# Ternary steps spread over a stage, a row tile of 87 rows, halves in the first normalisation, and last statistics by TensorE

## The diff under test

- The third row tile has 87 rows and no longer overlaps the second. The first normalisation of block 0 computes the shift of tile t between the two halves of the statistics of tile t+1, and tiles 1 and 2 are scaled in halves of the columns.
- One more ternary step stands in the v stage. In the ck stage nine follow, two in row block 0, three in block 1 and four in block 2 (before: none, two and eight).
- The copies for f8 of block 0 (`x3`) are done at steps 12 to 14 of cr, not 12 to 15.
- In f8, `DIRECT` (VectorE adds, not an accumulating DMA) also holds the last three units of block 1; squares and folds of the last pairs and the steps of layer norm 10 come sooner.
- The last statistics (layer norm 11): the last two chunks and their squares go into the sums as products of their own; the folds end with pair 6.

```diff
...
 XP = 344
 HEAD = 4
 EARLY = 12
-ROWS = (0, 128, 215)
+ROWS = (0, 128, 256)
+NROW = (128, 128, W + 1 - 256)
 FIRST = 3
 ABS = 5
 BEGIN = ((0, 0, 1, 7, 8, 10), (0, 0, 0, 0, 1, 3), (0, 0, 0, 0, 1, 3))
...
     def f8_tile(i):
         return (dif if i % 4 < 2 else tmp)[:, i % 2, :]
 
-    DIRECT = [16 * 2 + s for s in range(SL - 3, SL)]
-
-    MATH_AT = {(2, 0): 7, (12, 0): 8, (6, 1): 9, (5, 2): 10}
+    DIRECT = [16 * b + s for b in (1, 2) for s in range(SL - 3, SL)]
+
+    MATH_AT = {(2, 0): 7, (12, 0): 8, (6, 1): 9, (4, 2): 10}
     Z3_AT = {(4, 0): (7, 0), (6, 0): (7, 1), (8, 0): (7, 2), (10, 0): (7, 3),
              (13, 0): (8, 0), (15, 0): (8, 1), (1, 1): (8, 2), (3, 1): (8, 3),
              (9, 1): (9, 0), (11, 1): (9, 1), (13, 1): (9, 2), (15, 1): (9, 3),
-             (7, 2): (10, 0), (9, 2): (10, 1), (11, 2): (10, 2), (13, 2): (10, 3)}
+             (4, 2): (10, 0), (6, 2): (10, 1), (8, 2): (10, 2), (10, 2): (10, 3)}
 
     def wait_f8(e, s, b):
         i = 16 * b + s
         if i in DIRECT:
             e.wait_ge(s_x5, DIRECT.index(i) + 1)
         else:
-            e.wait_ge(s_fa[i % 4], 16 * (i // 4 + 1))
+            e.wait_ge(s_fa[i % 4], 16 * len([k for k in range(i % 4, i + 1, 4) if k not in DIRECT]))
 
     def wait_cv(e, s, b):
         if s < SL - TAIL:
...
             i = TAIL * b + s - SL + TAIL
             e.wait_ge(s_ca[i % 2], 16 * (i // 2 + 1))
 
+    CK_TERN = [(10, 0), (13, 0), (6, 1), (10, 1), (14, 1), (2, 2), (6, 2), (10, 2), (14, 2)]
     Z2_AT = [(15, 0), (1, 1), (4, 1), (8, 1)]
+    X3_AT = [range(0, 4), range(4, 10), range(10, 16), ()]
+
     CVS = [key for key in ORDER if key[0] == "cv"]
 
     def sync_prog(e):
...
         for t in range(3):
             for h in range(2):
                 e.dma_start(out=row(0, t)[:, 1024 * h:1024 * h + 1024],
-                            in_=xr[ROWS[t]:ROWS[t] + 128, 1024 * h:1024 * h + 1024]).then_inc(s_xr0[t][h], 16)
+                            in_=xr[ROWS[t]:ROWS[t] + NROW[t], 1024 * h:1024 * h + 1024]).then_inc(s_xr0[t][h], 16)
         for b in (1, 2):
             if b == 1:
                 e.wait_ge(s_w[SLOT[1]], 16)
...
         def tern_load(t):
             if t >= 2:
                 e.wait_ge(s_tern, t - 1)
-            if t == 6:
-                e.wait_ge(s_mm, U[("ck", 8, 0)] + 1)
+            if t == 7:
+                e.wait_ge(s_mm, U[("ck", 0, 0)] + 1)
             j = tern_buffer(t)
             e.dma_start(out=ff_dst(j), in_=half(t)).then_inc(s_ff[j], 16)
 
...
             e.dma_start(out=x4(b, 4 * g, 4), in_=x1s[b, :, 4 * g:4 * g + 4, :],
                         accum_op=ALU.add).then_inc(s_xa[b][g], 16)
 
+        e.memset(mean[:, :, :], 0.0).then_inc(s_gm, 1)
+        e.memset(var[:, :, :], 0.0).then_inc(s_gm, 1)
         e.memset(ident[:, :], 0.0).then_inc(s_id, 1)
         e.wait_ge(s_id, 1)
         e.affine_select(out=ident[:, :], in_=ident[:, :], pattern=[[-1, 128]], compare_op=ALU.not_equal,
...
         def lift(b, c):
             i = CH * b + c
             if c == 0:
-                e.wait_ge(s_za, 2 + b)
-                e.wait_ge(s_zd, 1 + 2 * b)
+                e.wait_ge(s_za, 3 + b if b else 2)
+                e.wait_ge(s_zd, 2 + 2 * b if b else 1)
+            if i == 8:
+                e.wait_ge(s_za, 3)
+                e.wait_ge(s_zd, 2)
             if i >= 2:
                 e.wait_ge(s_y1, i - 1)
             for t in range(3):
-                tr = e.transpose(ps[6 + i % 2][:, ROWS[t]:ROWS[t] + 128],
-                                 row(b, t)[:, 128 * c:128 * c + 128], ident[:, :])
+                tr = e.transpose(ps[6 + i % 2][:, ROWS[t]:ROWS[t] + NROW[t]],
+                                 row(b, t)[:, 128 * c:128 * c + 128], ident[0:NROW[t], 0:NROW[t]])
             tr.then_inc(s_lift, 1)
 
         def ln_stats(n):
...
             e.wait_ge(s_sf, 2 * (n - 3) + 2)
             e.matmul(ps[P_SQ][:, c0:343], ones[:, :], S2[S_SET[n]][:, 0, c0:343],
                      start=True, stop=True).then_inc(s_st, 1)
+
+        def last_stats():
+            f = FOLD[(11, 7)]
+            e.wait_ge(s_ab, 8)
+            for i in range(2):
+                wait_f8(e, SL - 2 + i, 2)
+                e.matmul(ps[P_SUM][:, 1:343], ones[:, :], x4c(2, SL - 2 + i)[:, 1:343],
+                         start=(i == 0), stop=False)
+            e.wait_ge(s_sf, 17)
+            e.matmul(ps[P_SUM][:, 1:343], ones[:, :], S[S_SET[11]][:, 0, 1:343],
+                     start=False, stop=True).then_inc(s_st, 1)
+            for i in range(2):
+                e.wait_ge(s_sq, SQI[(11, 7)] + 1 + i)
+                e.matmul(ps[P_SQ][:, 1:343], ones[:, :], sqt[:, f % 2, i, 1:343],
+                         start=(i == 0), stop=False)
+            e.wait_ge(s_sf, 18)
+            e.matmul(ps[P_SQ][:, 1:343], ones[:, :], S2[S_SET[11]][:, 0, 1:343],
+                     start=False, stop=True).then_inc(s_st, 1)
 
         def unit_begin(w, s, b):
             key = (w, s, b)
...
             e.wait_ge(s_xr[b][t], 16)
             if q:
                 e.wait_ge(s_sum, q)
-            e.activation(junk[:, :], row(b, t), AF.Copy, scale=_f32(1.0 / D),
-                         accum_out=mean[:, b, t:t + 1]).then_inc(s_sum, 1)
+            nr = NROW[t]
+            e.activation(junk[0:nr, :], row(b, t), AF.Copy, scale=_f32(1.0 / D),
+                         accum_out=mean[0:nr, b, t:t + 1]).then_inc(s_sum, 1)
             e.wait_ge(s_sum, q + 1)
-            e.activation(junk[:, :], row(b, t), AF.Square, scale=_f32(D ** -0.5),
-                         accum_out=var[:, b, t:t + 1]).then_inc(s_sum, 1)
-
-        def z1(b, t):
+            e.activation(junk[0:nr, :], row(b, t), AF.Square, scale=_f32(D ** -0.5),
+                         accum_out=var[0:nr, b, t:t + 1]).then_inc(s_sum, 1)
+
+        def z1(b, t, c0=0, c1_=D):
             e.wait_ge(s_nmr, 1 + t if b == 0 else 3 + b)
-            e.activation(row(b, t), row(b, t), AF.Identity, bias=nmr[:, b, t:t + 1],
+            e.activation(row(b, t)[:, c0:c1_], row(b, t)[:, c0:c1_], AF.Identity, bias=nmr[:, b, t:t + 1],
                          scale=rstd[:, b, t:t + 1]).then_inc(s_za, 1)
 
         def y1(b, c):
...
         e.wait_ge(s_ones, 1)
         e.activation(warm[:, 0:1], ones[:, 0:1], AF.Ln)
         rsqrt1(0, 0, 1)
+        z1(0, 0)
         rsqrt1(0, 1, 2)
-        z1(0, 0)
+        z1(0, 1, 0, D // 2)
         rsqrt1(0, 2, 3)
-        z1(0, 1)
+        z1(0, 1, D // 2, D)
         e.wait_ge(s_vec, 16)
         e.wait_ge(s_ones, 2)
-        e.wait_ge(s_gm, 2)
+        e.wait_ge(s_gm, 4)
         for b in range(3):
             for c in range(CH):
                 y1(b, c)
...
                 if b == 1 and s == SL - TAIL + 2:
                     math_rstd(6)
                 if b == 2:
-                    for k in range(4 * (s - SL + TAIL), 4 * (s - SL + TAIL + 1)):
+                    for k in X3_AT[s - SL + TAIL]:
                         x3(0, k)
             square3(b, SL - 1)
-        for k in range(4 * TAIL, 16):
-            x3(0, k)
-
         def square5(b, s):
             lo = lo_of("f8", b)
             square(9 + b, s // 2, x4(b, s - 1, 2)[:, :, 1 + lo:343], ("f8", s, b))
...
         for b in range(3):
             for s in range(SL):
                 evict("f8", s, b)
-                if s % 2 and s + b > 1:
+                if b and s == SL - 2:
+                    square5(b, s - 1)
+                elif (s, b) == (SL - 1, 1):
+                    square5(b, s)
+                elif s % 2 and s + b > 1 and (s, b) not in ((SL - 1, 2), (1, 2)):
                     square5(*((b, s - 2) if s > 1 else (b - 1, SL - 1)))
-                if (s, b) == (SL - 1, 2):
-                    square5(b, s)
                 if (s, b) in MATH_AT:
                     math(MATH_AT[(s, b)])
                 if b == 0 and 5 <= s < 13:
...
                 if b == 1 and 1 <= s < 9:
                     x3(2, 2 * s - 2)
                     x3(2, 2 * s - 1)
+        f = FOLD[(11, 7)]
+        e.wait_ge(s_fQ, f - 1)
+        for i in range(2):
+            wait_f8(e, SL - 2 + i, 2)
+            e.activation(sqt[:, f % 2, i, 1:343], x4c(2, SL - 2 + i)[:, 1:343], AF.Square).then_inc(s_sq, 1)
         math(11)
 
     def vector_prog(e):
...
             shift_rows(n, q, src, size)
 
         def bn1(t):
+            nr = NROW[t]
             for h in range(2):
                 e.wait_ge(s_xr0[t][h], 16)
                 for q in (2 * h, 2 * h + 1):
-                    e.bn_stats(out=bnst[:, t, q, :], in_=row(0, t)[:, 512 * q:512 * q + 512]).then_inc(s_bs, 1)
+                    e.bn_stats(out=bnst[0:nr, t, q, :],
+                               in_=row(0, t)[:, 512 * q:512 * q + 512]).then_inc(s_bs, 1)
+                if t and h == 0:
+                    nmr0(t - 1)
             e.wait_ge(s_bs, 4 * t + 4)
-            e.bn_aggr(out=mv[:, t, :], in_=bnst[:, t, :, :]).then_inc(s_mv, 1)
```

(59 more changed lines are left out.)

## The computation

```python
h = _layernorm(x, ln1_g, ln1_b)
hp = _shift(h)
xr = tm_mu_r * h + (1.0 - tm_mu_r) * hp          # xk, xv alike
r = sigmoid(einsum('btc,dc->btd', xr, tm_Wr))
k = einsum('btc,dc->btd', xk, tm_Wk)
v = einsum('btc,dc->btd', xv, tm_Wv)
ek = exp(tm_u + k)
x = x + einsum('btc,dc->btd', r * (ek * v / (ek + 1e-08)), tm_Wout)
h2 = _layernorm(x, ln2_g, ln2_b)                 # xr2, xk2 mixed with the shift
r2 = sigmoid(einsum('btc,dc->btd', xr2, cm_Wr))
k2 = square(relu(einsum('btc,dc->btd', xk2, cm_Wk)))
x = x + r2 * einsum('btc,dc->btd', k2, cm_Wv)
# around it
x = _layernorm(x_in + x)
scale = mean(abs(weight))
w_t = clip(round(weight / (scale + 1e-10)), -1.0, 1.0)
x = _layernorm(x + (einsum('bsi,oi->bso', x, w_t * scale) + bias))
```

## Baseline

| what | value |
|---|---|
| median time of 3 runs | 1027.52 us |
| the profiled execution: its time, and the span of its slowest core | 1032.32 us, 1030.8 us |
| spans of the 8 cores | 1020.0 to 1030.8 us |
| TensorE (PE) busy | 943.6 us, 92% |
| VectorE (DVE) busy | 569.6 us, 55% |
| DVE busy in 450 to 590 us | 116.06 of 140 us |
| one ternary step on DVE | 759 ns + 1340 ns |
| PE products of one unit | 16 x about 0.144 us at full clock |
| from 645 to 663 us | PE busy 2.71 us, granted clock 0.59, DMA share 1.04 |
| from 663 to 680 us | PE busy 17.00 us, granted clock 0.93, 110 products |

### Profiler output for the unedited kernel

One profiled execution on the slowest core, in us unless ns is written; L12 is line 12 of the kernel. 1 busy time (PEld: TensorE's weight loads), 2 busy tenths in 40 slices (PEclk: granted clock), 3 DMA queues, 4 the chain that ended last, 5 costly groups with the idle time before them and its releaser, 6 DMA issues.

```text
span 1030.8 us, 18682 instructions; the slowest of 8 cores (1020.0 to 1030.8 us)
## 1 busy us (share of the span) xinstructions
PE 943.6 (92%) x6326; PEld 629.6 (61%) x6326; DVE 569.6 (55%) x805; ACT 359.2 (35%) x661; POOL 228.0 (22%) x310
## 2 busy tenths in 40 slices
PE   1798799999999999999999989499999999999991
PEld 0465566666666666666666656266666666566660
DVE  4999941111213303459897883234565547588687
ACT  3867411344421120122427642111111114476440
POOL 2632420000000002000245543101120112333320
PEclk9799999999999999999999999699999999999995
DMA  8980146999966789944995059998999962654763
GB/s 188 219 210 2 21 61 114 223 241 228 260 123 116 137 190 135 201 178 167 190 205 114 1 124 199 236 224 177 234 230 236 201 127 35 185 81 70 185 150 131
DMA packets 49916, 163.64 MB, mean 159 GB/s; under 512 B 5536, under 2 KB 17056, under 8 KB 49056
## 3 DMA queue, kind: packets, MB, share of 16 engines
q0 software_dynamic: 27216, 81.34, 46.6%
q1 hardware_dynamic: 17424, 55.75, 18.0%
q10 hardware_dynamic: 5184, 25.36, 7.1%
HBM read 190.09 MB, written 21.10 MB: 205 GB/s over the span
## 4 chain that ended last, share of the span: by engine, by line
PE 61%; DVE 14%; DMA 10%; issue 8%; ACT 4%; DVEq 1%; POOL 1%; SPq 0%; ACTq 0%; POOLq 0%
PE ps L621 59%; DMA ffst<-wt_ffn 8%; DVE M L1014 5%; DVE X L965 2%; ACT aT L817 2%; DMA rows<-xr 1%; DVE S L1056 1%; DVE X L1073 1%; DVE S L1053 1%; DVE mb L1109 1%; DVE x4b L965 1%; PE ps L557 1%; DVE w_t L1039 1%; DVE Xh L1109 1%; PE ps L568 1%
## 5 line engine op out<-in xcount | busy, mean ns | idle before, releaser
L621 PE MATMUL ps<-M,wsl 128*128 128x342 bf16 (+1 forms) x2304 | 350.3, 312 | 4.8 <-DVE mb L1026 3.7
L621 PEld LDWEIGHTS ps<-M,wsl 128*128 128x128 bf16 x2304 | 227.9, 99 | 115.1 <-issue 7.0
L621 PE MATMUL ps<-Xh,wsl 128*128 128x342 bf16 (+1 forms) x1536 | 225.5, 310 | 15.3 <-DVE Xh L1109 15.3
L621 PE MATMUL ps<-mb,wsl 128*128 128x342 bf16 (+2 forms) x1536 | 226.0, 309 | 4.2 <-DVE mb L1109 4.0
L621 PEld LDWEIGHTS ps<-Xh,wsl 128*128 128x128 bf16 x1536 | 150.2, 98 | 90.4 <-issue 15.8
L621 PEld LDWEIGHTS ps<-mb,wsl 128*128 128x128 bf16 x1536 | 149.1, 97 | 81.0 <-issue 6.1
L621 PE MATMUL ps<-Xh,w 128*128 128x342 bf16 (+1 forms) x768 | 114.8, 310 | 2.0 <-ACT Xh L824 1.6
L1024 DVE TENSOR_TENSOR tmp<-ps,s_t 128x342 f32<-128x342 f32 (+1 forms) x41 | 21.0, 512 | 164.8 <-PE ps L621 131.8
L621 PEld LDWEIGHTS ps<-Xh,w 128*128 128x128 fp8e4 x768 | 75.7, 99 | 41.1 <-issue 4.6
L1014 DVE SCALAR_TENSOR_TENSOR M<-dif,vec,aT 128x342 bf16<-128x342 f32 (+1 forms) x144 | 89.9, 696 | 8.1 <-POOL dif L465 8.1
L765 ACT ACTIVATE r_t<-ps 128x342 f32<-128x342 f32 (+1 forms) x48 | 21.7, 454 | 136.3 <-PE ps L621 131.8
(11 more groups left out here) (115 smaller groups left out, 792.6 us busy)
## 6 DMA issues: line engine op xcount, KB each, us to landing
ffst<-wt_ffn SPq DMA_DIRECT2D x64, 512.0 KB, 10.5
X<-xB ACTq DMA_DIRECT2D x12, 688.0 KB, 12.4
x1s<-X ACTq DMA_DIRECT2D x12, 688.0 KB, 10.6
wsl<-wt_r POOLq DMA_DIRECT2D x16, 512.0 KB, 10.3
wsl<-wt_k POOLq DMA_DIRECT2D x16, 512.0 KB, 11.0
wsl<-wt_v POOLq DMA_DIRECT2D x16, 512.0 KB, 10.4
wsl<-wt_o POOLq DMA_DIRECT2D x16, 512.0 KB, 20.1
wsl<-wt_ck POOLq DMA_DIRECT2D x16, 512.0 KB, 20.2
```

What stands on the lines that cost most here:

```text
L621: mm = e.matmul(bank(key)[:, lo:W], lhs[:, k, :], rhs, start=(k == 0), stop=(k == CH - 1))
```

## On the chip

The kernel needs nearly the same time, 0.4% more.

| | before | after |
|---|---|---|
| median time | 1029.78 us (8 runs) | 1033.46 us (8 runs, 1031.78 to 1035.99) |
| ratio to before | 1 | 1.004, 95% interval 1.0025 to 1.0055 |
| profiled execution: time, span of the slowest core | 1032.32, 1030.8 us | 1035.99, 1034.4 us |
| TensorE busy | 943.6 us | 944.1 us |

The kernel became slower by 0.4%. The last two columns are differences that I worked out; the last but one is how much later the point lies, the last what the stretch up to it added.

A forecast was written before the change was run, and what follows sets the result against it. TensorE was taken as busy 92% of the span, so only its gaps and the end could be won. Gains of 12 + 2 + 1 + 4 = 19 us took 1027.5 to 1008.5 us, range 1002 to 1018.

The forecast's parts named there:

- shorter load: At the start, with an earlier shift and halves, it should let the transposes begin near 19.5 us: 2 us gained together.
- Closing the gap ahead of cr: TensorE's 15.3 us wait for Xh: 13 us close, about 2 lost to half clock, mb wait grows 3; net gain 12 us.
- The start: Transposes waiting for ScalarE's scaling of row tile 1, which ends at 21.5 us, should begin near 19.5: 2 us gained.
- The copies for f8: Copies one step sooner take 1 us of TensorE's 1.6 us wait ahead of f8.
- The end: From last eviction to variance, 8.9 us shrink to about 4.9 by TensorE summing the last pair and an earlier fold: 4 us.
- The other side: Earlier ternary steps starve mb, their loads land late, cr and cv weights run short: 1034 us; chance of slower 0.02.

## Review

### Why the prediction was wrong

The main cause of the measured outcome is the load of the 87-row tile, which only three of the 16 DMA engines carried. The forecast said that the transposes would begin 2 us sooner, near 19.5 us, and took the "shorter load" as a gain. They began at 35.8 us on the slowest core, 14.3 us later than before in the median of the cores. 87 is 3 x 29, and with only this load in flight (12 to 13 us) the mean share of the 16 DMA engines was 0.19, three of them. These three had their part of the first weights to carry as well, and the last rows landed at 32.2 us. With 96 rows, nothing else changed, the transposes began at 20.1 us and the kernel took 0.9917 of the time of before instead of 1.004; with 90 rows (15 x 6) 0.9901; with 89, a prime, one engine carried the load (share 0.06) and the kernel took 1079 us; and the 87-row tile alone, put into the kernel before, cost 1.5%. The Trainium skill, "DMA: Bandwidth & Descriptors", in the section on why a DMA increments its semaphore by 16, states this rule: for the number of engines, the code that splits a DMA looks at the size of the slowest dimension (of those longer than 1) on each of its two sides and "picks the largest k ≤ 16 that divides both". By that rule 87 gives 3, 89 gives 1, 90 gives 15 and 96 gives 16. The traces agree for 87 and 89 rows: 0.19 and 0.06 are 3/16 and 1/16; for 90 and 96 rows only the early landing and the times speak for it. I failed to ask, of a load whose row count changed, how it is split, and took bytes as the only measure.

This load is the larger part of the miss, but not all of it. The forecast was 19 us faster and the kernel was 4 us slower, 23 us apart. Between 87 and 96 rows lie 0.0123 of 1030 us, some 13 us. With 96 rows the kernel gained 0.8%, 8.5 us, which is still less than half of the forecast; most of the other 10 us is in two terms that were too high, the ternary steps (7 us for 12) and the end (no measurable gain for 4, once its price in f8 is paid).

Point by point, the forecast and what the runs showed:

- **Closing the gap ahead of cr, net 12 us won.** The mechanism was right: VectorE stood behind late ternary loads, and the wait of 15.3 us for Xh is gone. The size was off. With 96 rows, undoing the spread cost 0.7%, 7 us. The median gain behind ck was 12.7 us, for 15 forecast from the slowest core (before, the gap was 8.8 to 15.3 us by core). Against it stood 5.6 us in ck, for 3 forecast: three more ternary steps of VectorE ahead of the last mb, seen as the wait for mb that grew from 4.0 to 5.8 us on the slowest core (core 1) and as half clock behind it (granted clock 0.86 from 575 to 587 us, 1.00 in the like stretch of before, 561 to 573 us). TensorE also waited for ck weights, up to 2.0 us in all by core, which it did not before.
- **The start, 2 us won.** The failed step: a shorter load was counted as a faster one, and 14.3 us were lost. It was slower by its three engines, as above. The new order itself did what was forecast: with 96 rows the transposes began at 19.8 us in the median instead of 21.2, 1.4 us won.
- **The copies for f8, 1 us won.** More: from the first product of f8 to the sums of layer norm 7 the median fell from 8.9 to 6.3 us. It did not last: TensorE then waited for VectorE at the sums of layer norm 9.
- **The end, 4 us won.** Right at the tail itself: 8.9 us from the last eviction to the variance became 4.6. What the forecast left out is the price in the same stage. From the sums of layer norm 7 to the last product f8 grew by 5.9 us in the median: TensorE waited 2.70 us for the sums of layer norm 9 and 2.25 us for those of layer norm 10, and ran at half clock for some time behind each wait (granted clock 0.81 from 937 to 946 us and 0.84 from 975 to 986 us, 1.00 in the like stretches of before; 0.50 is 1.2 GHz). With the whole f8 stage in its old order and 96 rows the kernel took 0.9926 of before, with the new one 0.9917: no difference. The old order takes back the second of the two waits (the sums one unit later, three VectorE adds fewer) but not the first. For the first I have only an argument: VectorE was already the bound there before (its last fold ended as TensorE reached the sums), and TensorE now reaches them sooner after the start of f8.
- **The other side.** It named mb starved and weights run short, 1034 us. The time came out at 1033.5, but by another road; TensorE waited for weights of ck, cr and cv by at most 2.2 us in all on any core, and for mb by 5.8 us in the median, for 4.0 before. That the number was met is chance.

The sum by medians over the cores: +14.3 (transposes), -2.0 (up to o), +5.4 (ck), -11.7 (up to layer norm 6), -2.6 (start of f8), +5.9 (f8), -4.2 (end) make 5.1 us, beside 4.1 us by the measured ratio (0.004 x 1029.8).

In blocks 1 and 2, where the last row load is 696 KB, the 87 rows cost nothing that shows: from the transposes to the first product of o it is 382.7 us in the median with 87 rows, 383.2 with 96 and 383.6 with 90. All three are shorter than the 384.8 of before, so the row count is not what gave these 2 us back; what did stays open, and so does the wait for the sums of layer norm 9.

### What to carry to other kernels

When a tile's row count changes, check how the count splits over 16 DMA engines before counting its bytes; a few overlapping or wasted rows (90 or 96 for 87) are far cheaper than an awkward number. Read the DMA share of a stretch in which a single load is in flight (here 12 to 13 us): a share of n/16 gives the number of engines. Look by queue whether it is alone, since a second load can sit on the same few engines and leave the share as it is. And where TensorE and VectorE are near balance, as in f8 here, shortening the tail by moving VectorE's work forward is paid in the middle of the stage; look at the next waits for sums as well as at the tail.

### What the runs showed of the hardware unexpectedly

- The engines of one load follow its row count: 3 for 87 (share 0.19, 78 GB/s while it is alone), 1 for 89 (share 0.06, 27 GB/s). A count that splits over 15 (90 rows, ratio 0.9901) was as fast as one that splits over 16 (96 rows, ratio 0.9917).
- Loads of two queues share an engine: with 87 rows, from 25 to 28 us, the row loads had 7.4% and the weights 12.2% of the time of the 16 engines, together the three engines of the row load; the rate fell from 78 to 53 GB/s.
- A load on one engine delays others that use it: with 89 rows, the chain that ended last held a 512 KB load of r weights of 30.90 us, for a median of 11.6 us for the same loads in the first 60 us of the kernel before.
